# Mamba-type recurrence: two PSUM banks for the state sums, four for the decays, and a later product with z

**Profile.** How to read it: one execution, slowest core, us unless ns; L and a number is a source line. 1 busy time by engine, 2 the same in 40 slices (tenths; PEclk the granted TensorE clock), 3 DMA queues, 4 the chain that set the end, 5 groups by cost and what they waited for, 6 DMA issues and landing times. The chain is left out here.

```text
span 760.2 us, 10520 instructions
## 1 busy us (share of the span) xinstructions
PE 642.7 (85%) x3166; PEld 406.6 (53%) x3166; DVE 592.7 (78%) x1040; ACT 438.4 (58%) x790; POOL 475.6 (63%) x393
## 2 busy tenths in 40 slices
PE   7779778996599875578886999999999989799991
PEld 5333213351134310145444899989998964588860
DVE  6787889899998999998887777677797866444328
ACT  3576797697997888757673454545454331344420
POOL 4079689888998999999762333323444446156540
PEclk9899887998689985588999999999999999899997
DMA  7093244426144445844025843534342132445318
GB/s 190 22 215 71 61 97 111 111 63 152 26 102 100 112 111 127 231 110 105 11 83 146 254 141 116 184 120 144 120 142 93 47 112 84 129 152 161 113 39 296
DMA packets 61621, 91.35 MB, mean 120 GB/s; under 512 B 13589, under 2 KB 46552, under 8 KB 61566
## 3 DMA queue, kind: packets, MB, share of 16 engines
q1 hardware_dynamic: 52190, 76.19, 38.0%
q0 software_dynamic: 3936, 8.72, 3.1%
q10 hardware_dynamic: 5440, 5.77, 2.3%
HBM read 36.54 MB, written 22.62 MB: 78 GB/s over the span
## 5 line engine op out<-in xcount | busy, mean ns | idle before, releaser
L610 DVE TENSOR_TENSOR_SCAN h<-ps,hlast,b_in 128x512 f32<-128x512 f32 x256 | 306.3, 1261 | 9.5 <-ACT ps L501 8.3
L305 POOL TENSOR_TENSOR b_in<-rep,b_rep 128x1024 f32<-128x1024 f32 x126 | 294.4, 2359 | 28.9 <-DVE h L610 28.7
L501 ACT ACTIVATE ps<-rep,neg_a 128x512 f32<-128x512 f32 x256 | 171.3, 684 | 43.2 <-DVE h L610 42.4
L818 PE MATMUL ps<-h,pick 128*32 128x512 f32 x512 | 80.2, 705 | 39.7 <-DVE h L610 39.5
L651 PE MATMUL ps<-xnT,w_in 128*128 128x512 f32 x128 | 64.6, 653 | 9.9 <-ACT xnT L358 4.7
L1122 POOL DMA_INDIRECT rows_by_token<-yt,yrow x46 | 44.7, 972 | 43.7 <-issue 28.2
L1261 DVE TENSOR_TENSOR p_lo<-ps,p_hi 128x512 fp32r<-128x512 f32 x64 | 35.1, 592 | 36.1 <-ACT p_hi L1133 35.0
L1529 PE MATMUL ps<-v_hi,p_hi 128*128 128x256 f32 x208 | 59.9, 288 | 1.2 <-DVE x_res L1384 1.2
L818 PEld LDWEIGHTS ps<-h,pick 128*32 128x32 f32 x512 | 10.9, 115 | 91.5 <-DVE h L610 77.8
L1529 PE MATMUL ps<-v_lo,p_hi 128*128 128x256 f32 x208 | 58.4, 281 | 0.0
L1529 PE MATMUL ps<-v_hi,p_lo 128*128 128x256 f32 x208 | 58.2, 280 | 0.0
(11 more groups left out here) (269 smaller groups left out, 1372.1 us busy)
## 6 DMA issues: line engine op xcount, KB each, us to landing
rep<-dt_u SPq DMA_DIRECT2D x248, 128.0 KB, 2.4
mask_sb<-in_mask_BxSxS_ik_dram SPq DMA_DIRECT2D x16, 800.5 KB, 4.6
xt<-rows_by_block SPq DMA_DIRECT2D x23, 258.0 KB
rows_by_block<-pad SPq DMA_DIRECT2D x4, 1032.0 KB, 9.3
rows_by_token<-pad ACTq DMA_DIRECT2D x4, 1024.0 KB, 6.1
yb<-rows_by_token SPq DMA_DIRECT2D x4, 512.0 KB, 6.3
w_exp<-L_ffn_expert_gate_w_dram SPq DMA_DIRECT2D x15, 128.0 KB
w_exp<-n_L_ffn_expert_up_w_dram SPq DMA_DIRECT2D x15, 128.0 KB
```

Of the source, the lines that this page charges most:

```text
L305: pool.tensor_tensor(b_in[:, (t - 1) % NB:(t - 1) % NB + 2, :], u_rep[:, n % 2, j - 1:j + 1, :], b_rep[q % 2][:, g, :].unsqueeze(1).to_bro ...
L501: act.activation(psA[:, t % NDA, :], dt_rep[:, n % 2, j, :], ACT.Exp, scale=neg_a[:, k:k + 1]).then_inc(exp_ready, 1)
L610: dve.tensor_tensor_scan(h[:, QC * (s % NH) + j, :], psA[:, t % NDA, :], b_in[:, t % NB, :], hlast[:, k:k + 1], ALU.mult, ALU.add).then_in ...
L818: last = pe.matmul(psY[32 * j:32 * j + 32, :], pick[:, :], h[:, QC * (s % NH) + j, :], start=False, stop=(g == NG - 1))
```

**Starting point.**

| what | value |
|---|---|
| timed runs | 759.01 us median, 758.87 to 760.02 |
| span of the profiled execution | 760.2 us |
| first scan starts | 46.3 us |
| last scan starts | 401.3 us |
| VectorE busy over the span | 592.7 us (78%) |
| TensorE busy over the span | 642.7 us (85%) |
| TensorE idle before the `skip_d` product, released by the product with z | 16.0 us |
| mean granted TensorE clock | 0.910 |

**Reference program.**

```python
xz = layernorm(x) @ W_in;  x_proj, z = split(xz, 2)              # 512 channels each
xc = silu(causal_conv4(x_proj) + conv_b)
dt_in, B = split(xc @ W_x, 2);  dt = softplus(dt_in @ W_dt + b_dt)
h[t] = h[t-1] * exp(dt[t] * A) + dt[t] * B[t] * xc[t]            # 512 channels x 16 states
y = (h.sum(states) + xc * D) * silu(z)
x = x + y @ W_out
```

**Modification.** The eight PSUM banks are dealt out anew. Before, psF had two, psY one and the decays five (NDA = 5). Now psF has two, psY two and the decays four (NDA = 4). Block n sums in psY bank n mod 2, and its `skip_d` product waits for the product with z of block n-2, not of block n-1. VectorE's product with z of a block comes after scan 6 of the next block (counted from 0) where it came after scan 2. The banks of the first chunk's start and of the last projections are renamed to fit, and ScalarE's wait for `v_evac` before decay 4 goes.

```diff
-NB, NDA, NDT, NH = 8, 5, 5, 3
+NB, NDA, NDT, NH = 8, 4, 5, 3
+Y_GATE = 6
...
-        psY = ps[:, 2 * BANK:3 * BANK]
-        psA = ps[:, 3 * BANK:8 * BANK].rearrange("p (s n) -> p s n", s=NDA)
-
-        psV = [psF[:, 1, :], psF[:, 0, :], psY, psA[:, KM, :]]
-        psL = [psF[:, 0, 0:DM], psF[:, 1, 0:DM]] + [psA[:, t % NDA, 0:DM] for t in (TILES * NQ - 5, TILES * NQ - 4)]
+        psY = ps[:, 2 * BANK:4 * BANK].rearrange("p (s n) -> p s n", s=2)
+        psA = ps[:, 4 * BANK:8 * BANK].rearrange("p (s n) -> p s n", s=NDA)
+
+        psV = [psF[:, 1, :], psF[:, 0, :], psY[:, 0, :], psY[:, 1, :]]
+        psL = [psF[:, 0, 0:DM], psF[:, 1, 0:DM], psY[:, (KM * NQ - 2) % 2, 0:DM], psA[:, (TILES * NQ - 4) % NDA, 0:DM]]
...
                 if t < NG:
                     act.wait_ge(br_ready, t + 1)
-                if t == KM:
-                    act.wait_ge(v_evac, KM)
                 if t >= NDA:
                     act.wait_ge(scanned, t - NDA + 1)
...
-                dve.tensor_tensor(zs[q % 2][:, m, :], psY, zs[q % 2][:, m, :], ALU.mult).then_inc(gated, 1)
+                dve.tensor_tensor(zs[q % 2][:, m, :], psY[:, n % 2, :], zs[q % 2][:, m, :], ALU.mult).then_inc(gated, 1)
...
-                if t % 16 == 2 and t > 16:
+                if t % 16 == Y_GATE and t > 16:
                     gate(t // 16 - 1)
...
                 if g == 0:
-                    if n:
-                        pe.wait_ge(gated, n)
-                    pe.matmul(psY, skip_d[:, n % KM, :], xc[n // KM % 2][:, n % KM, :], start=True, stop=False).then_inc(skipped, 1)
+                    if n >= 2:
+                        pe.wait_ge(gated, n - 1)
+                    pe.matmul(psY[:, n % 2, :], skip_d[:, n % KM, :], xc[n // KM % 2][:, n % KM, :], start=True, stop=False).then_inc(skipped, 1)
                 pe.wait_ge(scanned, QC * (s + 1))
                 for j in range(QC):
-                    last = pe.matmul(psY[32 * j:32 * j + 32, :], pick[:, :], h[:, QC * (s % NH) + j, :],
+                    last = pe.matmul(psY[32 * j:32 * j + 32, n % 2, :], pick[:, :], h[:, QC * (s % NH) + j, :],
                                      start=False, stop=(g == NG - 1))
```

More of the change, by code:

```diff
@@ L823, in _ @@
             for _ in range(WARM):
-                pe.transpose(psA[:, KM, 0:P], ident[:, :], ident[:, :])
+                pe.transpose(psY[:, 1, 0:P], ident[:, :], ident[:, :])
             normal(0)
```

**Predicted.** The prediction took VectorE to bound the kernel where the change acts. From 759.0 us it took 15.1 us of waits for the sum and added 10 us for the lost decay bank, giving 754; it predicted 754.5 us, range 748 to 762.

**Outcome.** The kernel now needs 0.67% more time.

The changed kernel takes 763.55 us (median of 9 runs, 760.29 to 767.96) beside 758.66 us for the kernel before (9 runs, 757.03 to 760.02). The ratio is 1.0067, with a 95% interval of 1.0047 to 1.0088: slower by about 5 us. Further down, microseconds that come from a ratio are worked out as the ratio's excess times 758 us; differences of medians can deviate from them by one or two.

A forecast was written before the change was run, and what follows sets the result against it.

The forecast's parts named there:

- VectorE bounds the recurrence: From 46 to 403 us VectorE sets the pace, with 306.3 us of scans and little more than 27.1 us of waits.
- The fifth bank costs up to 1.26 us in each of about nine bursts, 10 us in all: ScalarE's front-work bursts: its lead shrinks one scan, up to 1.26 us per burst, 11 us at most, put at 10.
- All six waits for the sum vanish, and that is 15.1 us off VectorE's path: VectorE's product with z, four scans (about 5.0 us) later: its six waits, longest 4.1 us, vanish, saving 15.1 us.
- near the start and near 380 us: Places where, above all, some of the removed 15.1 us was expected to turn into waits for ScalarE.
- With two sum banks TensorE no longer stands still for the product: TensorE at the product with z: its standing still was to end with two sum banks; no size of its own.
- What the recurrence saves or loses passes to the end: End of the recurrence: attention starts when it ends, so savings pass on, 759.0 - 15.1 + 10 giving 754.
- GpSimd has slack: GpSimd's inputs in the recurrence: with 28.7 us of slack, they hardly matter.
- The rival, in which each of 22 decays and softplus results comes 1.26 us later, 28 us lost against 15.1 us: VectorE's 12 softplus and 10 decay waits, no burst absorbing any: 772 us; chance of slower, 0.21.

**Why the prediction was wrong.**

It forecast 754.5 us (its own sum, 759.0 - 15.1 + 10, is 753.9), faster, within 748 to 762 us; measured were 763.55 us, slower.

**The main cause of the slowdown is the lost decay bank.** With four decay banks alone and nothing else changed, the kernel took 768.07 us beside 757.45 us (ratio 1.0143): 10.8 us lost by the ratio. The later product with z, which gains only with the second sum bank, gave back about 4.5 us (768.46 us with the product put back after scan 2, ratio 1.0126, against 1.0067 for the change as it stands). The sum of the two, +10.8 and -4.5, is +6.3 us; +5.1 us were measured, and the rest is within the noise of the two kernels with the early product, 1.0143 and 1.0126.

**"VectorE bounds the recurrence": right as a share, too simple as a rule.** It is busy for 331.9 of the 364 us from 46 to 410 us, but in the stretches with front work it meets an engine that is just as full: TensorE is busy for all of the 24 us from 130 to 154 us. The prediction treated its waits as separate losses.

**"The fifth bank costs up to 1.26 us in each of about nine bursts, 10 us in all": right in the sum and the cause, not burst by burst.** Four banks alone raised the waits for decays and softplus results from 12.0 to 20.5 us, lengthened the recurrence by 8.2 us and the kernel by 10.8 us. But only six places, all from 162 us on, grew, by 0.96 to 1.83 us each; near 200 and 290 us results came late for which VectorE had not waited at all before; and before 115 us next to nothing was added. Typical is the burst near 222 us, where the wait grew from 0.79 to 1.98 us, about one scan of 1.26 us. The reason is the shorter lead: ScalarE may write a decay only one scan later, comes that much later to its silu or softplus, and returns that much later.

**"All six waits for the sum vanish, and that is 15.1 us off VectorE's path": the step that failed.** They did vanish, but only about 4.5 us came off the path; with the loss of 10 us that is the whole sign of the result. The rest turned into other waits, since TensorE or ScalarE was itself late there. The fairest count is between the two kernels with four decay and two sum banks, which differ in the place of the product alone. The later product took 14.7 us of waits off the product (15.6 to 0.9 us) and added 5.2 us at the residual additions, 3.4 us for the carried state, 1.0 us for softplus results and 0.5 us for decays: 10.1 us of 14.7 came back. The longest wait, 4.5 us at 371 us, became four waits for decays, 2.9 us together, from 364 to 374 us. The end of the first chunk shows how a wait comes back. VectorE and TensorE before and then after (start, length, instruction, idle before):

```profile
123.14 4.52 PE L651 MATMUL ps<-xnT,w_in 128*128 128x512 f32 x8
...
145.76 1.07 PE L818 MATMUL ps<-h,pick 128*32 128x512 f32 x8
146.76 3.70 PE L666 MATMUL ps<-xp,conv_d 128*128 128x512 f32 x8
146.90 0.69 DVE L560 TENSOR_TENSOR zs<-ps,zs 128x512 f32<-128x512 f32 x1 [2.75 <-PE ps L818]
...
150.30 1.02 PE L815 MATMUL ps<-xc,skip_d 128*128 128x512 f32 x2
...
152.25 1.99 PE L673 MATMUL ps<-w_out,zs 128*128 128x256 f32 x8
...
155.75 0.40 DVE L545 TENSOR_TENSOR x_res<-ps,x_res 128x256 f32<-128x256 f32 x1
```

```profile
123.61 5.40 PE L650 MATMUL ps<-xnT,w_in 128*128 128x512 f32 x8 [0.66 <-ACT xnT L359]
...
148.11 3.70 PE L665 MATMUL ps<-xp,conv_d 128*128 128x512 f32 x8
149.37 0.66 DVE L559 TENSOR_TENSOR zs<-ps,zs 128x512 f32<-128x512 f32 x1
...
151.64 1.02 PE L814 MATMUL ps<-xc,skip_d 128*128 128x512 f32 x2
...
153.59 1.99 PE L672 MATMUL ps<-w_out,zs 128*128 128x256 f32 x8
...
155.62 0.42 DVE L544 TENSOR_TENSOR x_res<-ps,x_res 128x256 f32<-128x256 f32 x1 [2.05 <-PE ps L672]
```

TensorE goes through convolution, `skip_d`, sums and projection without a gap in both, and the projections begin 5.49 and 5.48 us after the start of the convolution. VectorE loses 2.75 us at the product before, none after, and stands at the same residual addition at 155.7 us either way. Two things ate the gain. Before, the first eight products of the projection ended at 154.24 us, 1.5 us before VectorE came for them: even with an unchanged TensorE only 1.5 of the 2.75 us could be gained. And in the changed kernel they ended at 155.58 us, 1.34 us later, because TensorE's whole unbroken run from 123 us on was later: it began 0.47 us later, as the first scan had (0.48 us), and its first products with W_in took 5.40 us instead of 4.52 us. In them TensorE ran at the lower of its two clock levels (granted clock 0.50) from 124 to 127 us, where before it left that level before 125 us. Why that stretch fell differently is open: with the product put back after scan 2 these products took 3.70 us, with four decay banks alone 5.40 us, both with four decay banks. In the changed kernel the wait is 2.05 us at the first addition and 1.30 us at the next, 5.8 us over three chunks. That the late product does not lose time through these waits is shown by the run with the early product kept for those block ends alone: 762.66 us (ratio 1.0060), with the 5.8 us gone from the residuals and 4.7 us back at the product.

At 78 us it is ScalarE. The sum's wait of 3.00 us became a wait of 3.41 us for the carried state. ScalarE before and after:

```profile
74.22 1.28 ACT L376 ACT_TABLE_LOAD   x1
75.52 1.91 ACT L376 ACTIVATE xc<-xc 128x2048 f32<-128x2048 f32 x1
77.44 1.28 ACT L377 ACT_TABLE_LOAD   x1
78.74 0.69 ACT L501 ACTIVATE ps<-rep,neg_a 128x512 f32<-128x512 f32 x1
79.37 0.19 ACT L505 ACTIVATE hlast<-h 128x4 f32<-128x4 f32 x1
```

```profile
75.23 1.28 ACT L377 ACT_TABLE_LOAD   x1
76.53 1.91 ACT L377 ACTIVATE xc<-xc 128x2048 f32<-128x2048 f32 x1
78.46 1.28 ACT L378 ACT_TABLE_LOAD   x1
79.75 0.69 ACT L500 ACTIVATE ps<-rep,neg_a 128x512 f32<-128x512 f32 x1
80.38 0.19 ACT L504 ACTIVATE hlast<-h 128x4 f32<-128x4 f32 x1
```

VectorE at the same place, before and then after:

```profile
77.98 0.69 DVE L560 TENSOR_TENSOR zs<-ps,zs 128x512 f32<-128x512 f32 x1 [3.00 <-PE ps L818]
78.59 9.72 DVE L610 TENSOR_TENSOR_SCAN h<-ps,hlast,b_in 128x512 f32<-128x512 f32 x8
```

```profile
80.58 3.63 DVE L609 TENSOR_TENSOR_SCAN h<-ps,hlast,b_in 128x512 f32<-128x512 f32 x3 [3.41 <-ACT hlast L504]
```

A silu with its two table loads, 4.5 us, holds ScalarE both times, and the copy of the carried state comes behind it. Before, VectorE had been stopped by TensorE's sum until 77.9 us; it needed that copy one scan after the product, at about 79.8 us, and the copy had ended at 79.56 us. So only about 0.2 us could be gained there: with the first wait gone, the copy ended the next one. The prediction allowed for such a change "near the start and near 380 us", but within the 10 us of loss, which the missing bank alone already filled.

**"With two sum banks TensorE no longer stands still for the product": right, but worth nothing by itself.** Its idle time before the product with xc fell from 16.0 us to none; with the early product and two sum banks it was 0.5 us, and that kernel was as slow as the one with a single sum bank.

**"What the recurrence saves or loses passes to the end": right, to within 2.6 us.** The recurrence was longer by 8.2 us with four decay banks alone, 8.5 us with the product put back after scan 2, 5.5 us with the early product at the ends of the chunks and 4.1 us in the changed kernel; the timed kernels, by their ratios, were longer by 10.8, 9.5, 4.5 and 5.1 us.

**"GpSimd has slack": right.** VectorE waited 0.9 us for inputs, before and after.

**The rival, in which each of 22 decays and softplus results comes 1.26 us later, 28 us lost against 15.1 us, fell too**: in the changed kernel the waits for them grew by 9.3 us, not by 28 us.

**What to carry to other kernels.**

A wait on the busiest engine is worth its length only if the engine that ends it has slack there; follow that engine's own timeline through the wait, and if it runs without a gap, much of the wait only moves to the next meeting point; here 10.1 of 14.7 us came back. A buffer in a ring between two engines is worth up to about one period of the consumer for every burst in which the producer is away, so count the bursts that end in a wait, or nearly do, before taking a buffer; here six of them added 7.3 us of waits, and the kernel lost 10.8 us for one PSUM bank. A later consumer and a second buffer for its data belong together: the later product alone made this kernel 1.65% slower, the second bank alone changed nothing that could be measured, and only both together gave 4.5 us.

**What the runs showed of the hardware.**

In these runs a scan whose decay and input both lay in SBUF was slowed by GpSimd, often though not every time, and one whose decay lay in PSUM was not. In one and the same kernel, with every fifth decay buffer in SBUF, the PSUM scans took 1256 ns on average and the SBUF scans 2283 ns. The extremes, in the trace's list for that tile (min, median, max in ns):

```profile
L611 DVE TENSOR_TENSOR_SCAN h<-fifth,hlast,b_in x51: 1253/2525/3382, 53.0 to 432.9; 128x512 f32<-128x512 f32 x51
```

The shortest, 1253 ns, is as fast as from PSUM. That GpSimd is the cause is seen from the three SBUF scans that ran while it stood idle, at 263.7, 411.3 and 432.9 us: they took 1.27, 1.28 and 1.25 us, and every SBUF scan above 1.3 us overlapped one of its products. Not every overlap costs, as the scan at 388.7 us took 1.30 us beside one. The longest adds 2.13 us, nearly one of GpSimd's products of 2.36 us. GpSimd's products lengthened as well, from 2360 to 2562 ns on average. The Trainium skill, page "SBUF — State Buffer", section "Who interferes with whom", says that a VectorE instruction with two SBUF inputs contends with a GpSimd instruction that reads SBUF, and that one with at most one SBUF input does not, outside VectorE's 2-port modes. This trace agrees: 2283 ns on average with two, 1256 ns with one, beside a GpSimd whose products fill 320 of the 392 us of the recurrence. So in this kernel the decay's place in PSUM is worth about 1 us per scan.
